# Pair products of an embedding tower: one PSUM operand for each VectorE product, GpSimd takes five differences, and another beginning

## What was changed

- The chunks to be split rise from 11 of 20 to 14 of 20 per unit, so 6 are plain. VectorE makes 9 differences (from zs), GpSimd 5 (from zr to z_plo). ScalarE rounds all 14.
- Every product of VectorE has one operand in SBUF and one in PSUM: own and hop, the second factors of layer 0, are copied by ScalarE to two PSUM buffers (factor) that they share with the hidden rows. zs lies in PSUM and has one buffer of three banks. In exchange cur0 and cur1 have one buffer each, and the small network one.
- On VectorE each difference follows right behind the products of its own step; before, the products of the next step came in between.
- A unit's rows go to HBM by one DMA, before by four. For the first three units, three more DMAs write the repeated rows straight from SBUF, where before a copy from HBM to HBM did so.
- At the beginning the products of unit 0 come ahead of the pair products of unit 2, and ScalarE issues the stores of hidden rows 0 and 1 and the load of hidden rows 0.

The core of the diff (`FACTORS` lists the ScalarE copies in their order; `FIRST_WRAPS` the repeated rows):

```diff
+DVE_LO = (2, 2, 2, 3)
+POOL_LO = (2, 2, 1, 0)
+SPLIT = tuple(a + b for a, b in zip(DVE_LO, POOL_LO))
 PLAIN = tuple(SI - n for n in SPLIT)
-SMAX, PMAX = max(SPLIT), max(PLAIN)
+REST = tuple(SI - n for n in DVE_LO)
+DMAX, LMAX, SMAX, RMAX = max(DVE_LO), max(POOL_LO), max(SPLIT), max(REST)
...
+ZR_BUFS, HI_BUFS, LO_BUFS, PLO_BUFS = 3, 3, 2, 2
...
-        cur0 = [ps(f"cur0_{k}", [P, U]) for k in range(2)]
-        cur1 = [ps(f"cur1_{k}", [P, U]) for k in range(2)]
-        hid_ps = [ps(f"hid_ps{k}", [P, U]) for k in range(2)]
-        top_ps = ps("top_ps", [P, M1, RS])
-        out_ps = ps("out_ps", [P, M1, RS])
+        cur0 = ps("cur0", [P, U])
+        cur1 = ps("cur1", [P, U])
+        factor = [ps(f"factor{k}", [P, U]) for k in range(2)]
+        zs = ps("zs", [P, DMAX, U])
+        mlp_ps = ps("mlp_ps", [P, M1, RS])
...
+            def make_plo(u, t):
+                n, k = TJ * u + t, pooled(u, t)
+                pool.wait_ge(phi_made, k + 1)
+                if k >= PLO_BUFS:
+                    pool.wait_ge(plo_used, k - PLO_BUFS + 1)
+                nc.gpsimd.tensor_tensor(z_plo[k % PLO_BUFS][:, 0:POOL_LO[t], :], zr[n % ZR_BUFS][:, 0:POOL_LO[t], :],
+                                        z_hi[n % HI_BUFS][:, DVE_LO[t]:SPLIT[t], :].bitcast(f32), ALU.subtract).then_inc(plo_made, 1)
+
+            pool.wait_ge(rows_made, 1)
+            for u in range(EB):
+                gather(u, 0, FG)
+            for u in range(UNITS):
+                for t in range(TJ):
+                    if t in POOLED:
+                        make_plo(u, t)
+                    if u + EB < UNITS:
+                        gather(u + EB, POOL_GATHERS[t], POOL_GATHERS[t + 1])
...
+                sp.dma_start(bass.AP(x_dram.tensor, u * X_UNIT, [[DIM, P], [FB * U, FG], [1, DIM]]),
+                             emb[q][:, :, :]).then_inc(x_stored[q], 16)
+                if u < DIRECT_UNITS:
+                    for row, g0, g1, p0, p1 in FIRST_WRAPS:
+                        sp.dma_start(bass.AP(x_dram.tensor, u * X_UNIT + row * U, [[DIM, p1 - p0], [FB * U, g1 - g0], [1, DIM]]),
+                                     emb[q][p0:p1, g0:g1, :]).then_inc(x_stored[q], 16)
...
+                nc.scalar.activation(z_hi[n % HI_BUFS][:, 0:DVE_LO[t], :], zs[:, 0:DVE_LO[t], :], ACT.Copy).then_inc(hi_made, 1)
+
+            def round_phi(u, t):
+                n = TJ * u + t
+                act.wait_ge(zr_made, n + 1)
+                nc.scalar.activation(z_hi[n % HI_BUFS][:, DVE_LO[t]:SPLIT[t], :], zr[n % ZR_BUFS][:, 0:POOL_LO[t], :], ACT.Copy).then_inc(phi_made, 1)
+
+            def move_factor(k):
+                kind, u, t = FACTORS[k]
...
+                src = {"own": own[:], "hop": hop[:], "hid": hid_rep[u % 2][:, t, :]}[kind]
+                rows = P if kind == "hid" else PAIR0
+                nc.scalar.activation(factor[k % 2][0:rows, :], src, ACT.Copy).then_inc(factor_moved, 1)
...
+            move("own", 0, 0)
+            move("hop", 0, 0)
             relu0(0)
-            move_hidden(0)
+            store_hidden(0)
+            move("own", 1, 0)
+            move("hop", 1, 0)
+            act.wait_ge(h_stored[0], 16)
+            act.dma_start(hid_rep[0][:], bass.AP(h_dram.tensor, 0, [
+                [TJ * U, GJ], [0, GI], [1, TJ * U]])).then_inc(hid_in[0], 16)
             relu0(1)
+            store_hidden(1)
+            move("hid", 0, 0)
             for u in range(UNITS):
-                move_hidden(TJ * u + 1)
                 round_hi(u, 0)
                 if u:
                     relu1(u - 1)
-                move_hidden(TJ * u + 2)
+                if 0 < u < UNITS - 2:
+                    move("hop", u + 2, 0)
+                round_phi(u, 0)
+                move("hid", u, 1)
                 round_hi(u, 1)
+                if u:
+                    move("hid", u, 2)
+                round_phi(u, 1)
+                if u == 0:
+                    move("own", 2, 0)
+                    move("hop", 2, 0)
+                    move("hid", 0, 2)
+                move("hid", u, 3)
                 if u + 2 < UNITS:
                     relu0(u + 2)
                 r, q = u // RU - 1, u % RU
...
                     mlp2(r)
                 elif r >= 0 and q == 3:
                     mlp3(r)
-                move_hidden(TJ * u + 3)
                 round_hi(u, 2)
+                round_phi(u, 2)
+                round_hi(u, 3)
+                if u + 3 < UNITS:
+                    move("own", u + 3, 0)
                 if u + 1 < UNITS:
-                    move_hidden(TJ * u + 4)
-                round_hi(u, 3)
+                    move("hid", u + 1, 0)
...
+            def make_products(u, t):
+                n, k = TJ * u + t, FACTOR_AT["hid", u, t]
+                dve.wait_ge(factor_moved, k + 1)
+                if n:
+                    dve.wait_ge(lo_made, n)
+                nc.vector.tensor_tensor(zs[:, 0:DVE_LO[t], :], feat_rep[u % 2][:, 0:DVE_LO[t], :],
+                                        factor[k % 2][:].unsqueeze(1).broadcast_to([P, DVE_LO[t], U]), ALU.mult).then_inc(zs_made, 1)
+                if n >= ZR_BUFS:
+                    dve.wait_ge(zr_used, n - ZR_BUFS + 1)
+                    dve.wait_ge(plo_made, pooled_to(n - ZR_BUFS))
+                nc.vector.tensor_tensor(zr[n % ZR_BUFS][:, 0:REST[t], :], feat_rep[u % 2][:, DVE_LO[t]:, :],
+                                        factor[k % 2][:].unsqueeze(1).broadcast_to([P, REST[t], U]), ALU.mult).then_inc(zr_made, 1)
 
             def make_lo(u, t):
                 n = TJ * u + t
                 dve.wait_ge(hi_made, n + 1)
                 if n >= LO_BUFS:
-                    dve.wait_ge(split_used, n - LO_BUFS + 1)
-                nc.vector.tensor_tensor(z_lo[n % LO_BUFS][:, 0:SPLIT[t], :], zs[n % ZS_BUFS][:, 0:SPLIT[t], :],
-                                        z_hi[n % HI_BUFS][:, 0:SPLIT[t], :].bitcast(f32), ALU.subtract).then_inc(lo_made, 1)
+                    dve.wait_ge(lo_used, n - LO_BUFS + 1)
+                nc.vector.tensor_tensor(z_lo[n % LO_BUFS][:, 0:DVE_LO[t], :], zs[:, 0:DVE_LO[t], :],
+                                        z_hi[n % HI_BUFS][:, 0:DVE_LO[t], :].bitcast(f32), ALU.subtract).then_inc(lo_made, 1)
...
+            for u in range(2):
+                make_z0_near(u)
+                make_z0_far(u)
             sum0(0)
             sum0(1)
             for u in range(UNITS):
-                if u + 2 < UNITS:
-                    make_z0(u + 2)
+                ahead = 0 < u < UNITS - 2
+                if ahead:
+                    make_z0_near(u + 2)
                 dve.wait_ge(feat_in[u % 2], 16 * (u // 2 + 1))
-                for t in range(TJ):
-                    dve.wait_ge(hid_moved, TJ * u + t + 1)
-                    make_split(u, t)
-                    if t:
-                        make_lo(u, t - 1)
-                    make_plain(u, t)
-                    if u and t == 2:
-                        sum1(u - 1)
+                make_products(u, 0)
+                make_lo(u, 0)
+                if ahead:
+                    make_z0_far(u + 2)
+                make_products(u, 1)
+                make_lo(u, 1)
+                if u == 0:
+                    make_z0_near(2)
+                    make_z0_far(2)
+                else:
+                    sum1(u - 1)
+                make_products(u, 2)
+                make_lo(u, 2)
+                make_products(u, 3)
                 if u + 2 < UNITS:
                     sum0(u + 2)
-                make_lo(u, TJ - 1)
+                make_lo(u, 3)
...
+            def pool_lo(u, t):
+                n, k = TJ * u + t, pooled(u, t)
+                pe.wait_ge(plo_made, k + 1)
+                for s in range(POOL_LO[t]):
+                    last = nc.tensor.matmul(cur1[:], w1_hi[:, S_AT[t] + DVE_LO[t] + s, :], z_plo[k % PLO_BUFS][:, s, :], start=False, stop=False)
+                last.then_inc(plo_used, 1)
...
+                        last = nc.tensor.matmul(cur1[:], w1_lo[:, S_AT[t] + s, :], z_hi[n % HI_BUFS][:, s, :], start=False, stop=False)
+                    last.then_inc(hi_used, 1)
+                    if t - 1 in POOLED:
+                        pool_lo(u, t - 1)
                     pe.wait_ge(lo_made, n + 1)
-                    for s in range(SPLIT[t]):
-                        last = nc.tensor.matmul(bank[:], w1_hi[:, S_AT[t] + s, :], z_lo[n % LO_BUFS][:, s, :], start=False,
-                                                stop=t == TJ - 1 and s == SPLIT[t] - 1)
-                    last.then_inc(split_used, 1)
+                    for s in range(DVE_LO[t]):
+                        last = nc.tensor.matmul(cur1[:], w1_hi[:, S_AT[t] + s, :], z_lo[n % LO_BUFS][:, s, :], start=False,
+                                                stop=t == TJ - 1 and s == DVE_LO[t] - 1)
+                    last.then_inc(lo_used, 1)
+                    if u == 0 and t == 1:
+                        layer0(2)
```

(125 more changed lines are left out.)

95 lines of the change are left out of this document (45 added, 50 removed).

## The computation

```python
x0 = e                                                     # 1024 x 39 x 16
z0 = einsum('bid,bjd->bdij', x0, x0).reshape(B, D, 39 * 39)
cur0 = relu(einsum('bdk,kl->bld', z0, W0))                 # 128 outputs
next_h, direct0 = split(cur0, 2, axis=1)                   # 64 each
z1 = einsum('bid,bjd->bdij', x0, next_h).reshape(B, D, 39 * 64)
cur1 = relu(einsum('bdk,kl->bld', z1, W1))
z = sum(concatenate([direct0, cur1], axis=1), axis=-1)     # 192 per sample
h = relu(concatenate([z, dense_ctx], axis=1) @ W_top1 + b_top1)
h = relu(h @ W_top2 + b_top2)
y = h @ W_top3
```

## The kernel as it stood

| what | value |
|---|---|
| device time, median of 3 runs (lowest, highest) | 801.09 us (798.93, 803.71) |
| profiled execution: its own time, its span in the trace | 801.14 us, 799.4 us |
| busy over the span: TensorE, VectorE, GpSimd, ScalarE | 738.2, 720.1, 551.9, 299.9 us |
| busy from 120 to 720 us: TensorE, VectorE, GpSimd, ScalarE | 598.6, 600.0, 460.7, 247.5 us |
| the same stretch: granted TensorE clock, DMA share, bytes moved | 1.00, 0.79, 187 GB/s |
| TensorE busy in 0 to 20, 20 to 40, 40 to 60, 60 to 80 us | 0.0, 13.1, 7.7, 5.0 us |
| one gather on GpSimd, 200 to 600 us: mean; shortest in 400 to 426 us | 1,937 ns; 0.94 us |
| one VectorE product of three chunks (one SBUF, one PSUM operand), 200 to 600 us, mean | 1,735 ns |
| chain that ended last: TensorE, VectorE, DMA | 78%, 7%, 7% |

### One profiled run, no edit

One profiled execution on the slowest core, in us unless ns is written; L12 is line 12 of the kernel. 1 busy time (PEld: TensorE's weight loads), 2 busy tenths in 40 slices (PEclk: granted clock), 3 DMA queues, 4 the chain that ended last, 5 costly groups with the idle time before them and its releaser, 6 DMA issues.

```text
span 799.4 us, 7020 instructions
## 1 busy us (share of the span) xinstructions
PE 738.2 (92%) x2384; PEld 428.4 (54%) x2384; DVE 720.1 (90%) x515; ACT 299.9 (38%) x378; POOL 551.9 (69%) x324
## 2 busy tenths in 40 slices
PE   0632999999999999999999999999999999999997
PEld 0211555556655556556655556556655555556665
DVE  1121999999999999999999999999999999999993
ACT  1000443433434443433434444433443444333542
POOL 6777788888888888888888888888888850000000
PEclk9966899999999999999999999999999999999999
DMA  4656888888777788777777788877777778875500
GB/s 122 151 130 156 189 196 196 180 201 200 182 182 183 175 200 205 195 174 170 186 175 188 182 187 205 206 170 168 187 186 183 180 176 204 201 188 130 125 1 1
DMA packets 81352, 136.15 MB, mean 170 GB/s; under 512 B 52155, under 2 KB 58734, under 8 KB 69380
## 3 DMA queue, kind: packets, MB, share of 16 engines
q1 hardware_dynamic: 71076, 133.06, 68.5%
q0 software_dynamic: 10240, 2.64, 3.0%
HBM read 128.84 MB, written 8.20 MB: 171 GB/s over the span
## 4 chain that ended last, share of the span: by engine, by line
PE 78%; DVE 7%; DMA 7%; issue 3%; POOL 2%; SPq 2%; ACT 0%; DVEq 0%
PE cur L421 27%; PE cur L407 11%; PE cur L430 9%; PE cur L427 9%; PE cur L426 9%; PE cur L410 8%; POOL emb L149 2%; DVE zs L353 2%; DVE z_lo L368 2%; DMA near<-x_dram 2%; PE out_ps L450 2%; PE top_ps L442 2%; DMA x_dram<-emb 2%; DMA emb<-table,ids_sb 1%; DMA h_dram<-act 1%
## 5 line engine op out<-in xcount | busy, mean ns | idle before, releaser
L149 POOL DMA_INDIRECT emb<-table,ids_sb x320 | 551.7, 1724 | 100.7 <-issue 97.2
L270 ACT ACTIVATE z_hi<-zs 128x1536 fp32r<-128x1536 f32 (+1 forms) x128 | 176.7, 1380 | 302.4 <-DVE zs L353 302.1
L421 PE MATMUL cur<-zp,w_sb 128*128 128x512 f32 x576 | 268.6, 593 | 0.0
L368 DVE TENSOR_TENSOR z_lo<-zs,z_hi 128x1536 fp32r<-128x1536 f32 (+1 forms) x128 | 205.7, 1607 | 2.0 <-ACT z_hi L270 2.0
L353 DVE TENSOR_TENSOR zs<-feat_rep,hid_ps 128x1536 f32<-128x1536 f32 (+1 forms) x128 | 205.1, 1603 | 0.2 <-ACT hid_ps L278 0.2
L426 PE MATMUL cur<-z_hi,w_hi 128*128 128x512 f32 x352 | 190.2, 540 | 0.0
L360 DVE TENSOR_TENSOR zp<-feat_rep,hid_ps 128x1024 f32<-128x1024 f32 (+1 forms) x128 | 171.1, 1337 | 0.0
L421 PEld LDWEIGHTS cur<-zp,w_sb 128*128 128x128 f32 x576 | 108.6, 189 | 101.0 <-issue 90.5
L407 PE MATMUL cur<-z,w_sb 117*128 117x512 f32 x256 | 122.2, 622 | 33.7 <-DVE z L340 33.7
L427 PE MATMUL cur<-z_hi,w_lo 128*128 128x512 f32 x352 | 139.3, 396 | 0.0
L340 DVE TENSOR_TENSOR z<-near,own 117x2048 f32<-117x2048 f32 x32 | 72.8, 2275 | 46.1 <-DMA near<-x_dram 46.1
(11 more groups left out here) (24 smaller groups left out, 170.4 us busy)
## 6 DMA issues: line engine op xcount, KB each, us to landing
feat_rep<-x_dram SPq DMA_DIRECT2D x32, 1280.0 KB, 8.6
hid_rep<-h_dram SPq DMA_DIRECT2D x32, 1024.0 KB, 12.7
near<-x_dram SPq DMA_DIRECT2D x32, 936.0 KB
own<-x_dram SPq DMA_DIRECT2D x32, 234.0 KB
hop<-x_dram SPq DMA_DIRECT2D x32, 234.0 KB
emb<-table,ids_sb POOLq DMA_INDIRECT x320
h_dram<-act SPq DMA_DIRECT2D x32, 128.0 KB, 5.2
x_dram<-emb SPq DMA_DIRECT2D x128, 20.0 KB, 9.4
```

The lines of the kernel that those rows point to most:

```text
L149: nc.gpsimd.indirect_dma_start(emb[q][:, g, :], None, table, bass.IndirectOffsetOnAxis(ids_sb[:, u * FG + g:u * FG + g + 1], 0)).then_inc( ...
L270: nc.scalar.activation(z_hi[n % HI_BUFS][:, 0:SPLIT[t], :], zs[n % ZS_BUFS][:, 0:SPLIT[t], :], ACT.Copy).then_inc(hi_made, 1)
L368: nc.vector.tensor_tensor(z_lo[n % LO_BUFS][:, 0:SPLIT[t], :], zs[n % ZS_BUFS][:, 0:SPLIT[t], :], z_hi[n % HI_BUFS][:, 0:SPLIT[t], :].bitc ...
L421: last = nc.tensor.matmul(bank[:], w1_sb[:, P_AT[t] + s, :], zp[n % ZP_BUFS][:, s, :], start=t == 0 and s == 0, stop=False)
```

## On the chip

Run time went up by 7.1%.

The changed kernel takes 859.49 us (median of 4 runs, 855.19 to 863.20) against 801.72 us, a ratio of 1.0712 with an interval of 1.0671 to 1.0752: 58 us slower, where 779 us was forecast. The profiled execution took 863.06 us with a span of 861.2 us, against 801.14 and 799.4 us.

A forecast was written before the change was run, and what follows sets the result against it. TensorE and VectorE were taken as both full in the steady part, with TensorE setting the pace after the change. 801 - 14 (steady units) - 8 (beginning) = 779 us, range 764 to 797.

The forecast's parts named there:

- The step that failed: On GpSimd, per unit: ten gathers need 12.4 us, 9 us are free; its 5 differences had no price in the trace.
- VectorE: Steady part: differences per unit fall from 11 to 9, so VectorE loses 1.06 us and needs about 21.1 us.
- TensorE: Steady part: three more split chunks save 0.45 us per unit; TensorE sets the pace near 21.75 us, gaining 14 us.
- Beginning: Kernel start: the first product can start 15 us earlier, but following loads share the DMA queues; 8 us kept.
- The named way to be slower: Each unit: single zs buffer makes differences wait for ScalarE's rounding, 1.5 us VectorE stall, about 840 us; slower given 0.13.

## Looking back

### Why the prediction was wrong

**The main cause.** The change put GpSimd's five differences into the same program as its gathers, and with four row buffers (emb) the last gather of a unit then ends some 27 us after the unit's head, the start of its pair products. SyncE, which issues in order, waits for the gathers before it stores the rows (232.8 us of the 400 between 200 and 600 us). Meanwhile it cannot issue the loads of features and hidden rows, which do not need these rows; they then leave in one bunch with near, the rows that the pair products of a later unit read. Near lands late, VectorE waits 43.1 us of 400 for it, and a unit takes 24.74 us instead of 22.38. With a fifth row buffer, which lets GpSimd gather a unit further ahead, and nothing else changed, the kernel took 785.75 us instead of 859.49. With the fifth buffer and a wait of SyncE for the following unit's rows put in, so that only its late wait is back, it took 855.56 (one run). Removing the wait brings the time down and restoring it brings the time up again, so this cause is shown, not argued. With four buffers and the gathers moved ahead of the differences on GpSimd it took 788.81 us, so it is the order there that made the gathers too late. The strongest rival was that the change frees near's buffer later; freeing it earlier, with nothing else changed, left the kernel at 859.67 us (one run). What is not shown apart is how much the bunching of the loads adds to the later issue of near.

**The step that failed** was the one on GpSimd, which found room for its differences beside the ten gathers of a unit: "ten need 12.4 us ... 9 us per unit are free". As a sum it holds: a gather takes 0.95 us and 0.30 us pass to the next, the differences take 2 x 2.38 + 1.28 = 6.0 us, and GpSimd has room. But room was the wrong question. An engine with one program has an order as well as a sum, and here all ten gathers of a unit stand behind a difference that waits for ScalarE's rounding, and so for VectorE's products (86.8 us between 200 and 600 us), and six of them behind one that waits for TensorE (22.9 us). The same holds for SyncE, which the prediction did not look at: it only issues transfers and waits, and yet its wait sets the pace. The diff shows both orders; the prediction should have asked of each wait in them what stands behind it.

**VectorE: right.** It was forecast to need 1.06 us less per unit and not to gain from the place of an operand. Differences of two and three chunks cost 1.216 and 1.739 us, after 1.207 and 1.739, and VectorE was busy for 21.49 us per unit in the changed kernel after 22.38, 0.89 us less. With five row buffers VectorE was busy for 390.1 us of 400 and no longer sets the pace.

**TensorE: right, once SyncE no longer waits.** A unit was forecast to be 0.45 us shorter, with TensorE setting the pace. With five row buffers TensorE is busy for all of the 400 us, and 27 units from 115.42 to 708.00 us take 21.95 us each instead of 22.38, which is 0.43 us less. The forecast of 21.75 us set out from 22.2 us per unit, 400 us over 18 units; the starts of the pair products give 22.38.

**Beginning: half of it kept.** 8 us were forecast. The pair products of the fifth unit started at 123.31 us before and at 118.68 us in the changed kernel, 4.6 us earlier; with five row buffers at 115.42 us, 7.9 us earlier. SyncE's wait for gathers is one difference between these two: 9.7 us from 60 to 120 us with four buffers, none with five. The first product of layer 1 gained more, 80.95 to 62.69 us, where 15 us were forecast. Behind it VectorE waited 8.1 us for near of the fourth unit, whose rows took 13.2 us to be stored. The prediction kept only 8 of its 15 us because following loads share the DMA queues; that this is the reason was not tested.

**The sums.** Changed kernel: 27 units x (24.74 - 22.38) = 63.7 us lost, 4.6 us gained at the beginning, and the rest, 861.2 - 799.4 - 63.7 + 4.6 = 2.7 us, lost behind the last pair products. With five row buffers: 27 x 0.43 = 11.6 us and 7.9 us gained, 1.8 us lost at the end, 17.7 us of span. The forecast of 779 us is thus near what the kernel does without SyncE's wait (785.75 us), and far from what it does with it.

**The named way to be slower did not happen.** It was that a single buffer for zs makes VectorE wait for ScalarE's rounding, and 840 us for that. In 200 to 600 us VectorE stood still ahead of its differences for 2.9 us in all, 2.8 of them for TensorE to free a buffer. A time on the slow side was foreseen with 13%, for a reason that was wrong.

**What the change did for the gathers worked.** A gather took 948 ns instead of 1,937. By itself that bought no time, for SyncE never waited for gathers between 200 and 600 us before. But it made the room for the differences. In the kernel before, gathers and the gaps between them took all of GpSimd's 400 us (L149, 200 to 600 us: count, busy us, mean ns, idle before):

```profile
L149 POOL DMA_INDIRECT emb<-table,ids_sb x179 | 346.7, 1937 | 54.5 <-issue 54.5
```

### What to carry to other kernels

- Work given to an engine with spare time goes into a place in its program. Ask what then stands behind it, and who waits for that, as well as whether the sum fits: here 6 us of differences fitted into 9 us of room, and the kernel still lost 58 us; another order of the same instructions on GpSimd gave 788.81 us instead of 859.49.
- A queue that issues in order and waits for its data holds back every later transfer, whether that needs the data or not; here the load of the features left 6.8 us into its unit on average, and 2.0 us ahead of it with a fifth row buffer. Put into it first what the next stage lacks, and let it wait only for what is long there, for which one more small buffer was enough.
- When an engine waits for a DMA, follow the chain past the transfer to what held back its issue. Here the DMA engines were less busy on average than before (0.69 after 0.78) and full only in bursts, and the transfer named in the waits was not the root cause.

### What the runs showed of the hardware

VectorE products and differences with both operands in SBUF hold up GpSimd's gathers. In the kernel before, the gather that starts at 412.06 us takes 6.96 us; a difference and both pair products, all from SBUF, run without a gap from 412.59 to 418.20 us (start, us). Of the 178 gathers that begin between 200 and 600 us, 83 meet no such operation and take 0.94 or 0.95 us; the other 95 take as long as the time in which they meet one, and 0.8 to 1.4 us more.

```profile
412.06 6.96 POOL L149 DMA_INDIRECT emb<-table,ids_sb  x1 [0.30 <-issue]
...
412.59 1.74 DVE L368 TENSOR_TENSOR z_lo<-zs,z_hi 128x1536 fp32r<-128x1536 f32 x1
...
414.26 2.27 DVE L340 TENSOR_TENSOR z<-near,own 117x2048 f32<-117x2048 f32 x1
...
416.46 1.74 DVE L343 TENSOR_TENSOR z<-near,hop 117x1536 f32<-117x1536 f32 x1
```

In the changed kernel, where VectorE reads at most one SBUF operand in these operations, the gathers take 948 ns on average. The Trainium skill, "SBUF — State Buffer", in "SBUF: two separate sides", says that a VectorE operation with two SBUF inputs and a GpSimd operation that reads SBUF exclude one another; this trace agrees, with 6.96 us against 0.95, if a gather counts as such a GpSimd operation, which that section does not say.

GpSimd's differences cost 2.38 us for two chunks of 512 columns and 1.28 us for one, VectorE's 1.22 us for two. The Trainium skill, "GPSIMD Engine Reference", in "Elementwise — side-by-side cycle accounting", has GpSimd about twice as slow as VectorE for an operation on two tensors; the trace agrees (2.38 / 1.22 = 1.95).

The granted TensorE clock between 200 and 600 us was 0.98 on average in the changed kernel, in which TensorE had no work for 28 of the 400 us, and 1.00 (2.4 GHz throughout) with five row buffers, where it was busy all the time. What the lower clock in the changed kernel adds to its time was not separated.
